# One block for attention, projection and routing, with the attention tiles kept in SBUF and a slot table of signed token numbers

## The chip, the core and the metric

One core of a Trainium2 chip runs one program. The metric is the device time of one execution in microseconds (us). Five engines work side by side, each through its own list of instructions, and are ordered only by semaphores: TensorE (PE in the profile, PEld for its weight loads) multiplies matrices into PSUM, VectorE (DVE) and ScalarE (ACT) do elementwise work, GpSimd (POOL) fills constants and issues the indirect DMAs, SyncE (SP) issues most of the plain DMAs.

## The reference, cut to what matters

The input x has 256 channels and 64 x 64 pixels, so 4096 positions.

```python
x = x + conv(ln_c(x))                 # ln_c normalises over the 256 channels
t = tokens(x)                         # [4096, 256]
t = t + ffn(ln_t(t))                  # ln_t normalises over the 256 channels

def conv(x):                          # 8 heads of 32 channels
    q, k, v = split(w_qkv @ x)        # each [8, 4096, 32]
    q, k = l2norm(q), l2norm(k)
    attn = softmax(q @ k.T * temperature)           # [8, 4096, 4096]
    out = (attn @ v).transpose(0, 2, 1, 3).reshape(b, 256, 64, 64)
    return w_proj @ out               # contracts the 256 rows of the reshaped tensor

def ffn(x):                           # 8 experts, 256 -> 1024 -> 256
    top_w, top_i = top_k(x @ Wg + bg, 2)
    w = softmax(top_w)
    return sum over e of w[e] * (gelu(x @ W1[e] + b1[e]) @ W2[e] + b2[e])
```

The reshape matters here: row c of the reshaped tensor holds the attention outputs of the 16 queries 16c to 16c + 15, each with its 256 numbers (head times 32 plus channel). The projection thus contracts over groups of queries, at a fixed place r among the 16, a fixed head and a fixed channel.

## The kernel before

There are five stages, each in a block of its own; a block ends when all engines have reached its end.

`qkv_phase` normalises x over the channels, makes q, k and v with split high and low parts, stores q and k to DRAM (`qk_dram`) and keeps v in SBUF (`v_sb`). The change doesn't touch it, except that the host hands it x in another order.

`attention_phase` (L476) walks 16 pairs of a head and a half of the queries (2048), and in each 32 tiles of 128 keys. TensorE forms scores (L593) and products with v (L605), ScalarE the exponentials (L688), VectorE adds up the probabilities in three groups (L728), which TensorE then sums over the partitions (L625). After each pair the output is copied, the denominators are turned (`turn_denominators`, L633) and inverted (L703), the output is turned (L640) and normalised into `out_tok` (L709). This follow-up stands some steps into the next pair; after the last pair it stands alone (L666 to L668, L694, L695, L734, L735). Head h+1 is loaded while head h is worked on, into one half of `k_rows` and `q_rows` each (index h % 2). At the end SP stores `out_tok` to DRAM as `attn` (L567, L571).

A small block makes an identity matrix (L1511). `project_phase` (L738) loops over 8 blocks of 512 tokens: SP loads a block of `attn` and of x (L805, L806); TensorE projects (L868); VectorE adds x (L941), takes the statistics (L946, L951), and with ScalarE's root (L912) normalises the tokens (L959); the sum goes to `out` and the tokens to `tok` (L812, L815). TensorE turns the tokens (L880), ScalarE copies them (L918), TensorE multiplies by the gate weights (L891), VectorE adds the gate's bias (L969). At the end the first expert's weights are split (L926, L976).

`route_phase` (L989) ranks all 32 token tiles at once on VectorE (L1120 to L1130), counts with two matmuls how many tokens of an expert stand ahead of each (L1090, L1091), and works out each pair's slot (L1139 to L1166). Then it builds the slot table: a slot has a row (one of 128) and a column (one of 82), each of the 64 pair tiles gives a one-hot row matrix and one-hot columns that carry the token number (ScalarE, L1082) and the weight (VectorE, L1183), and 64 fp32 matmuls add them up (L1097). From this come `gather_idx`, `scatter_idx` and `slot_w`.

`expert_phase` (L1194) walks the experts' tiles of 256 slots. GpSimd copies two columns of numbers (L1298) and gathers 2 x 128 token rows (L1302), two tiles ahead; TensorE turns them (L1342); ScalarE and VectorE split them (L1395, L1446); TensorE does both layers (L1360, L1372) with Gelu (L1409) between; VectorE adds the bias (L1463) and multiplies by the weights (L1468), which it copied from `slot_w` (L1461); GpSimd scatters with addition (L1315). The next expert's weights are loaded (L1285, L1288) and split in an expert's first tile.

Of the kernel before, what the change touches and what calls it, by code (L numbers as in the profile page):

```python
# [1 line left out]

# [473 lines left out]
def attention_phase(nc, qk_dram, shift_dram, v_sb, k_rows, q_rows, attn_dram):  # L476
    QB = 4
    SB = HW // (QB * TB)
# [9 lines left out]
    TS = TB // P  # L488
# [19 lines left out]

    with ExitStack() as ctx:  # L509
        sb, ps, sem = allocators(nc, ctx)  # L510
        ones = sb("ones", [P, D], F32)
        probs = sb("probs", [P, NP, QB * TB], F32)
        group_sum = sb("group_sum", [P, 2, QB * TB], F32)
        ident = sb("ident2", [P, P], F32)
# [3 lines left out]
        out_tok = sb("out_tok", [P, KT, C], F32)  # L518
        ps_s = ps("ps_s", [P, NS, HQ], F32)
        ps_o = ps("ps_o", [P, TB], F32)  # L520
        ps_den = ps("ps_den", [P, TB], F32)
        even_loaded = sem("even_loaded")
        odd_loaded = sem("odd_loaded")
        consts_set = sem("consts_set")
        s_ready = sem("s_ready")
        exp_done = sem("exp_done")
        pv_done = sem("pv_done")
        add_done = sem("add_done")
        den_done = sem("den_done")
        o_copied = sem("o_copied")  # L530
        den_copied = sem("den_copied")
        den_turned = sem("den_turned")
        turned = sem("turned")
        rden_ready = sem("rden_ready")
        out_ready = sem("out_ready")
        out_stored = sem("out_stored")
        ident_set = sem("ident2_set")
        block = ctx.enter_context(nc.Block())

        head_loaded = [even_loaded, odd_loaded]  # L540
        LOADS = 6 * DMA
        attn_tok = attn_dram.rearrange("c (a n) -> (c a) n", n=C).rearrange("(k p) n -> p k n", p=P)
        out_sb = out_tok[:].rearrange("p (s j t) n -> p s t j n", s=SB, j=QB)

        @block.sync
        def _(sp):
            def load(h):
                u = h % 2
                for rows, part in ((0, 0), (D, 0), (2 * D, 1)):
                    sp.dma_start(k_rows[rows:rows + D, u].bitcast(F32),  # L550
                                 qk_dram[1, part, h * D:(h + 1) * D, :].bitcast(F32)).then_inc(head_loaded[u], DMA)
                sp.dma_start(q_rows[0:2 * D, u].bitcast(F32),
                             qk_dram[0, :, h * D:(h + 1) * D, :].bitcast(F32)).then_inc(head_loaded[u], DMA)
                sp.dma_start(q_rows[2 * D:3 * D, u].bitcast(F32),
                             qk_dram[0, 0, h * D:(h + 1) * D, :].bitcast(F32)).then_inc(head_loaded[u], DMA)
                sp.dma_start(q_rows[3 * D:3 * D + 1, u].bitcast(F32),
                             shift_dram[h:h + 1, :].bitcast(F32)).then_inc(head_loaded[u], DMA)

            load(1)
            for h in range(2, HEADS):  # L560
                sp.wait_ge(s_ready, HALVES * STEPS * (h - 1))
                load(h)

            early = slice(0, (HEADS - 2) * D)
            late = slice((HEADS - 2) * D, C)
            sp.wait_ge(out_ready, NSB - 2 * SB)
            sp.dma_start(attn_tok[:, :, early], out_tok[:, :, early]).then_inc(out_stored, DMA)  # L567
            for s in range(SB):
                sp.wait_ge(out_ready, NSB - SB + s + 1)
                tiles = slice(s * KT // SB, (s + 1) * KT // SB)  # L570
                sp.dma_start(attn_tok[:, tiles, late], out_tok[:, tiles, late]).then_inc(out_stored, DMA)  # L571
            sp.wait_ge(out_stored, DMA * (1 + SB))

        @block.gpsimd
        def _(pool):
            nc.gpsimd.memset(ident[:], 0.0).then_inc(ident_set, 1)
            pool.wait_ge(ident_set, 1)
            nc.gpsimd.affine_select(out=ident[:], in_=ident[:], compare_op=ALU.not_equal, fill=1.0, base=0,  # L578
                                    pattern=[[-1, P]], channel_multiplier=1).then_inc(ident_set, 1)
            pool.wait_ge(ident_set, 2)  # L580

        @block.tensor
        def _(pe):
            def scores(unit):
                m, half = unit // HALVES, unit % HALVES
                h, s, kt = m // STEPS, m // KT % SB, m % KT
                if h > 0 and m % STEPS == 0 and half == 0:
                    pe.wait_ge(head_loaded[h % 2], LOADS * ((h + 1) // 2))
                if unit >= NS:
                    pe.wait_ge(exp_done, unit - NS + 1)  # L590
                for j in range(HQ // TB):
# [3 lines left out]
                                          start=True, stop=True)  # L595
                mm.then_inc(s_ready, 1)

            def products(m):
                h, n, kt = m // STEPS, m // KT, m % KT
                if kt == 0 and n > 0:  # L600
                    pe.wait_ge(o_copied, n)
# [964 lines left out]
```

## Time and profile before

| | us |
|---|---|
| median of 3 runs | 1849.64 (1848.88 to 1850.21) |
| profiled execution | 1848.84 |
| its span, first to last instruction | 1847.1 |
| attention, first score to last product | 1112.5 |
| last product to first projection matmul | 21.0 |
| projection blocks | 59.1 |
| logits of the last blocks, ranking, slots | 30.6 |
| slot table | 25.4 |

The times of the stages are lengths of stretches that were cut at the starts and ends of instructions in the timeline. Busy time of an engine counts its instructions alone, not its waits. A wait is shown behind an instruction in square brackets, with what ended it.

### The profile page before, as it was taken

The numbers are of one execution on the slowest core, as the hardware profiler recorded it, in microseconds if no ns is written. First come the engines' busy times: TensorE is split into PE (matmuls) and PEld (weight loads), VectorE is DVE, ScalarE is ACT, GpSimd is POOL, SyncE is SP. The second block draws the span as 40 slices with busy tenths as digits, with TensorE's granted clock in tenths as the row PEclk, the third lists the DMA queues.
The fourth block names the chain that finished last, engine by engine and source line by source line (L and its number), as shares of the span: only waits on it lengthen the run. The fifth ranks groups of instructions, "written<-read, shape, count | busy, mean of one in ns | idle before, by whom it ended". The sixth has DMA issues, their size and how long they took to land. (4 is left out here: it accounts for less than half of the span.)

```text
span 1847.1 us, 30587 instructions
## 1 busy us (share of the span) xinstructions
PE 1746.7 (95%) x11484; PEld 1077.9 (58%) x11485; DVE 1465.4 (79%) x1225; ACT 1348.9 (73%) x1818; POOL 254.2 (14%) x245
## 2 busy tenths in 40 slices
PE   8979999999999999999999999994957999999997
PEld 6864444444444444444444444442847999999997
DVE  6867999999999999999999999994684535555543
ACT  4548889889889888888888888881245656665553
POOL 3000000000000000000000000000003555555554
PEclk9989999999999999999999999997968999999999
DMA  3663003003003003003004000005704334444222
GB/s 109 208 221 75 2 1 69 1 1 69 1 1 66 4 1 70 1 1 68 2 1 130 8 1 1 1 12 188 268 0 126 85 52 89 90 89 90 46 46 40
DMA packets 66044, 107.81 MB, mean 58 GB/s; under 512 B 11221, under 2 KB 45781, under 8 KB 64469
## 3 DMA queue, kind: packets, MB, share of 16 engines
q1 hardware_dynamic: 50860, 86.29, 15.8%
q0 software_dynamic: 14400, 19.93, 6.7%
q8 instruction: 64, 1.05, 0.3%
q10 hardware_dynamic: 688, 0.27, 0.1%
q14 instruction: 32, 0.26, 0.0%
HBM read 63.86 MB, written 39.45 MB: 56 GB/s over the span
## 5 line engine op out<-in xcount | busy, mean ns | idle before, releaser
L688 ACT ACTIVATE probs<-ps_s 128x1024 f32<-128x1024 f32 x1024 | 967.7, 1036 | 129.9 <-PE ps_s L593 126.8
L728 DVE TENSOR_TENSOR group_sum<-group_sum,probs 128x2048 f32<-128x2048 f32 x416 | 953.4, 2292 | 40.8 <-ACT probs L688 0.5
L593 PE MATMUL ps_s<-q_rows,k_rows 128*128 128x512 f32 x2048 | 594.9, 418 | 10.9 <-POOL ident L578 10.9
L593 PEld LDWEIGHTS ps_s<-q_rows,k_rows 128*128 128x128 f32 x2048 | 350.7, 188 | 372.9 <-ACT probs L688 303.1
L605 PE MATMUL ps_o<-probs,v_tokens 128*32 128x512 f32 x4096 | 513.0, 601 | 0.0
L1409 ACT ACTIVATE h_raw<-ps_h,b_cur 128x256 f32<-128x256 f32 x296 | 122.2, 463 | 150.2 <-PE ps_h L1360 148.4
L605 PEld LDWEIGHTS ps_o<-probs,v_tokens 128*32 128x32 f32 x4096 | 98.7, 108 | 222.7 <-issue 169.1
L1454 DVE TENSOR_TENSOR h_parts<-h_raw,h_parts 128x512 fp32r<-128x512 f32 x148 | 102.3, 692 | 129.0 <-ACT h_parts L1414 129.0
L1511 POOL MEMSET ident<- 128x128 f32 x1 | 0.2, 209 | 1125.1 <-POOLq L509 1125.1
L1315 POOL DMA_INDIRECT out<-y,s_cols x74 | 121.8, 1646 | 141.4 <-DVE y L1468 125.9
L1360 PE MATMUL ps_h<-xt_parts,w_first 128*128 128x256 f32 x960 | 117.0, 281 | 1.9 <-DVE xt_parts L1446 1.5
L1372 PE MATMUL ps_y<-w_first,h_parts 128*128 128x256 f32 x960 | 116.7, 281 | 0.0
L1360 PEld LDWEIGHTS ps_h<-xt_parts,w_first 128*128 128x128 f32 x960 | 114.7, 190 | 2.7 <-issue 2.7
L728 DVE TENSOR_TENSOR group_sum<-probs 128x2048 f32<-128x2048 f32 x48 | 109.7, 2286 | 5.8 <-ACT probs L688 5.7
L1372 PEld LDWEIGHTS ps_y<-w_first,h_parts 128*128 128x128 f32 x960 | 113.1, 189 | 0.0
L1372 PE MATMUL ps_y<-w_parts,h_parts 128*128 128x256 f32 x816 | 100.1, 282 | 0.0
L1302 POOL DMA_INDIRECT x_slots<-tok,g_cols x78 | 93.3, 1196 | 45.1 <-POOL g_cols L1298 33.0
L1414 ACT ACTIVATE h_parts<-h_raw 128x512 fp32r<-128x512 f32 x148 | 93.6, 632 | 7.6
L1360 PE MATMUL ps_h<-xt_parts,w_parts 128*128 128x256 f32 x816 | 98.8, 279 | 0.0
L1360 PEld LDWEIGHTS ps_h<-xt_parts,w_parts 128*128 128x128 f32 x816 | 97.1, 188 | 0.0
L1372 PEld LDWEIGHTS ps_y<-w_parts,h_parts 128*128 128x128 f32 x816 | 97.0, 189 | 0.0
L1463 DVE TENSOR_TENSOR y_bias<-ps_y,b_all 128x512 f32<-128x512 f32 x37 | 25.6, 691 | 83.8 <-PE ps_y L1372 83.7
(166 smaller groups left out, 1055.9 us busy)
## 6 DMA issues: line engine op xcount, KB each, us to landing
qk_parts<-parts SPq DMA_DIRECT2D x32, 512.0 KB, 3.7
w_raw<-W SPq DMA_DIRECT2D x16, 1024.0 KB, 5.7
k_rows<-qk_parts SPq DMA_DIRECT2D x21, 512.0 KB
q_rows<-qk_parts SPq DMA_DIRECT2D x7, 1024.0 KB
x_blk<-x SPq DMA_DIRECT2D x8, 512.0 KB, 3.7
a_blk<-attn SPq DMA_DIRECT2D x8, 512.0 KB, 5.4
x_blk<-x_rows SPq DMA_DIRECT2D x8, 512.0 KB, 6.5
out<-x_res SPq DMA_DIRECT2D x8, 512.0 KB, 7.2
```

The lines of the kernel that those rows point to most:

```text
L593: mm = nc.tensor.matmul(ps_s[:, unit % NS, j * TB:(j + 1) * TB], k_rows[:, h % 2, kt * P:(kt + 1) * P], q_rows[:, h % 2, q0:q0 + TB], star ...
L605: mm = nc.tensor.matmul(ps_o[j * D:(j + 1) * D, :], v_sb[:, kt, h * D:(h + 1) * D], probs[:, m % NP, j * TB:(j + 1) * TB], start=kt == 0, ...
L688: nc.scalar.activation(probs[:, m % NP, half * HQ:(half + 1) * HQ], ps_s[:, unit % NS], ACT.Exp).then_inc(exp_done, 1)
L728: nc.vector.tensor_tensor(group_sum[:, (NG * n + g) % 2], first, probs[:, m % NP], ALU.add).then_inc(add_done, 1)
L1302: nc.gpsimd.indirect_dma_start(out=x_slots[:, c], out_offset=None, in_=tok_dram[:, :], in_offset=bass.IndirectOffsetOnAxis(ap=g_cols[:, c: ...
L1315: nc.gpsimd.indirect_dma_start(out=acc_dram[:, :], out_offset=bass.IndirectOffsetOnAxis(ap=s_cols[:, c:c + 1], axis=0), in_=y[:, c], in_of ...
L1360: mm = nc.tensor.matmul(ps_h[:, jb, k], w1[u][:, a, c, j * P:(j + 1) * P], xt[:, b, c], start=n == 0, stop=n == CC * len(TERMS) - 1)
L1372: mm = nc.tensor.matmul(ps_y[:, s], h[:, a, j, s * P:(s + 1) * P], w2[u][:, b, j], start=j == 0 and n == 0 and s == 0, stop=j == HJ - 1 an ...
L1409: last = nc.scalar.activation(h_raw[:, jb % 2, k], ps_h[:, jb, k], ACT.Gelu, bias=b1_cur[:, u, j:j + 1])
L1414: nc.scalar.activation(h[:, HIGH, jb * PAIR:(jb + 1) * PAIR], h_raw[:, jb % 2], ACT.Copy).then_inc(h_high, 1)
L1454: nc.vector.tensor_tensor(h[:, LOW, jb * PAIR:(jb + 1) * PAIR], h_raw[:, jb % 2], h[:, HIGH, jb * PAIR:(jb + 1) * PAIR].bitcast(F32), ALU. ...
L1463: nc.vector.tensor_tensor(y_bias[:], ps_y[:], b2_all[:, bass.ds(e, 1)].to_broadcast([P, CH, C]), ALU.add).then_inc(bias_added, 1)
```

## The change

The host orders the 4096 positions by half of the queries, by r (0 to 15), and then by c, and orders the rows of x for the residual and the result to match. A tile of 128 queries then holds one r and 128 values of c, and a normalised and turned attention tile has those 128 values as partitions, so it is an operand of the projection as it stands. `out_all` keeps all of them in SBUF, 4 tiles by head and half; a block of the projection is one head. `attn` in DRAM goes.

Attention, projection and routing are in one block, `back_phase`; `attention` gives it functions for each engine. Tensors that are needed later lie over parts of `k_rows`, `q_rows` and `v_sb` that have been used up (`late_tensors`). The follow-up of the last attention pair is placed between the first blocks of the projection. The ranking runs in two parts, 28 token tiles and then 4. The slot table holds one number a slot, the token's number plus one, negative where the expert is the token's second choice; it is made with a tensor_scalar for the row and one for the column, for each of the 64 pair tiles, in groups of 4 through a ring of 16. The weights are stored in `tok` behind each token's 256 numbers, so the gather brings both, and the sign chooses one.

```diff
-def attention_phase(nc, qk_dram, shift_dram, v_sb, k_rows, q_rows, attn_dram):
+ROW = C + TOP_K
+def attention(nc, sem, psum, ident, ones, qk_dram, shift_dram, v_sb, k_rows, q_rows, probs, group_sum, out_raw,
+              den_raw, rden, out_all, marks):
...
-            products(KT * NSB - 1)
-            denominators(NSB - 1, 2)
-            turn_denominators(NSB - 1)
-            turn(NSB - 1)
+        products(KT * NSB - 1)
+        return (lambda: denominators(NSB - 1, 2), lambda: turn_denominators(NSB - 1), lambda: turn(NSB - 1))
...
+def back_phase(nc, x_rows, w_proj_t, Wg, bg, W1, b1, W2, b2, qk_dram, shift_dram, tok_dram, out_dram, v_sb, k_rows,
+               q_rows, late, ident, gather_idx, scatter_idx, slot_sel, tile_bounds):
...
+        @block.sync
+            attn_sync(sp)
...
+            sp.wait_ge(s_ready, units_of_head * (HEADS - 1))
+            sp.dma_start(w_proj[:], w_proj_t.rearrange("(c p) o -> p c o", p=P)).then_inc(w_proj_loaded, DMA)
...
+            for b in range(4):
+                load_x(b)
...
+            sp.wait_ge(pv_done, all_products)
+            sp.dma_start(w1_raw[:], W1[0].rearrange("(c p) h -> p c h", p=P)).then_inc(weights_loaded, DMA)
+            sp.dma_start(w2_raw[:], W2[0].rearrange("(j p) o -> p j o", p=P)).then_inc(weights_loaded, DMA)
+            for b in range(HEADS):
+                sp.wait_ge(res_ready, b + 1)
+                sp.dma_start(res_blocks[:, b], x_res[:, b % 2]).then_inc(res_stored[b % 2], DMA)
+                if b + 4 < HEADS:
+                    load_x(b + 4)
+                sp.wait_ge(tok_ready, b + 1)
+                sp.dma_start(tok_blocks[:, b, :, 0:C], x_tok[:, b % 2]).then_inc(tok_stored[b % 2], DMA)
+            sp.wait_ge(weight_ready, 1)
+            sp.dma_start(tok_tail, weight[:]).then_inc(weight_stored, DMA)
+            sp.wait_ge(weight_stored, DMA)
...
+        @block.tensor
+            last_denominators, last_turn_denominators, last_turn = attn_tensor(pe)
...
+                        mm = nc.tensor.matmul(ps_x[:, b % 2, s], out_all[:, c, b, s], w_proj[:, c],
+                                              start=c == 0, stop=c == CC - 1)
...
+            project(0)
+            last_denominators()
+            project(1)
+            last_turn_denominators()
+            turn(0)
+            project(2)
+            last_turn()
+            turn(1)
+            pe.wait_ge(o_copied, HEADS * SB)
+            gate(0)
+            for b in range(3, HEADS):
+                project(b)
+                turn(b - 1)
+                gate(b - 2)
+            gate(HEADS - 2)
+            turn(HEADS - 1)
+            gate(HEADS - 1)
...
+            for i in range(NP2):
+                if i % HOT == 0:
+                    pe.wait_ge(hot_ready, i // HOT + 1)
+                mm = nc.tensor.matmul(ps_tab[:], row_hot[:, i % RING], col_tok[:, i % RING], start=i == 0,
+                                      stop=i == NP2 - 1)
...
+        @block.vector
...
+            residual(0)
+            normalize(0)
+            residual(1)
+            normalize(1)
+            last_invert()
+            residual(2)
+            normalize(2)
+            last_norm()
+            add_bias(0)
+            for b in range(3, HEADS):
+                residual(b)
+                normalize(b)
+                add_bias(b - 2)
+                if 3 <= b < 7:
+                    split(b - 3)
+                if b == 4:
+                    constants()
+            add_bias(HEADS - 2)
+            dve.wait_ge(logits_ready, HEADS - 1)
+            choose(slice(0, NT - TS))
+            add_bias(HEADS - 1)
+            dve.wait_ge(logits_ready, HEADS)
+            choose(slice(NT - TS, NT))
...
+            for i in range(NP2):
+                if i % HOT == 0 and i >= RING:
+                    dve.wait_ge(hot_used, (i - RING) // HOT + 1)
+                nc.vector.tensor_scalar(row_hot[:, i % RING], iota_f[:], row_f[:, i:i + 1], None, ALU.is_equal)
+                last = nc.vector.tensor_scalar(col_tok[:, i % RING], iota_f[:, 0:N_COLS], col_f[:, i:i + 1],
+                                               tok_f[:, i // NT, i % NT:i % NT + 1], ALU.is_equal, ALU.mult)
+                if i % HOT == HOT - 1:
+                    last.then_inc(hot_ready, 1)
...
-        x_slots = sb("x_slots", [P, CH, C], F32)
+        x_slots = sb("x_slots", [P, CH, ROW], F32)
...
+            def gather(t, copies):
+
+                pool.wait_ge(xt_ready, START + t)
+                pool.wait_ge(w_taken, START + t)
+                nc.gpsimd.tensor_copy(g_cols[:], gather_idx[:, bass.ds(t * CH, CH)]).then_inc(g_copied, 1)
...
-            gather(0, first_copied, 1)
-            gather(1, second_copied, 1)
+            gather_by(gather_idx)
+            pool.wait_ge(xt_ready, START + 1)
+            pool.wait_ge(w_taken, START + 1)
+            gather_by(gather_idx[:, CH:2 * CH])
...
                 nc.vector.tensor_tensor(xt[:, LOW], ps_xt[:], xt[:, HIGH].bitcast(F32), ALU.subtract).then_inc(xt_low, 1)
+                dve.wait_ge(gathered, DMA * CH * (t + 1))
+                nc.vector.tensor_tensor(w_both[:], x_slots[:, :, C:ROW], slot_sel[:, bass.ds(t * CH, CH)], ALU.mult
+                                        ).then_inc(w_taken, 1)
+                dve.wait_ge(w_taken, START + t + 1)
+                nc.vector.tensor_tensor(w_next[:], w_both[:, :, 0], w_both[:, :, 1], ALU.add).then_inc(w_summed, 1)
...
+                dve.wait_ge(w_summed, t + 1)
+                nc.vector.tensor_copy(w_cols[:], w_next[:]).then_inc(w_copied, 1)
+                dve.wait_ge(w_copied, t + 1)
                 turned(t + 1)
...
-                nc.vector.tensor_copy(w_cols[:], slot_w[:, bass.ds(t * CH, CH)]).then_inc(w_copied, 1)
```

## Rows read from the trace of the kernel before

**Rows 1.** Stretches: length; PE, PEld, DVE, ACT, POOL busy; PE clock; DMA share, GB/s.

```profile
140.75:1253.22 1112.47, 1111.67 (x6640) 473.21 (x6640) 1065.87 (x494) 981.47 (x1055) 0.50 (x2) 1.00 0.10 24
1253.22:1274.23 21.01, 3.29 (x17) 1.62 (x17) 5.13 (x6) 1.20 (x2) 0.50 (x2) 0.61 0.32 95
1274.23:1333.30 59.07, 49.26 (x280) 43.79 (x280) 36.98 (x118) 10.82 (x16) 0.00 (x0) 0.90 0.92 314
1333.30:1363.85 30.55, 10.78 (x44) 9.76 (x44) 18.29 (x57) 6.13 (x5) 1.08 (x5) 0.50 0.05 17
1363.85:1389.23 25.38, 20.52 (x128) 19.64 (x128) 22.38 (x30) 17.11 (x64) 0.00 (x0) 0.87 0.00 1
```

**Rows 2.** Timeline, end of attention: start us, us, engine, line, operation, count, [idle before].

```profile
1237.90 19.06 DVE L728 TENSOR_TENSOR group_sum<-group_sum,probs 128x2048 f32<-128x2048 f32 x8
...
1250.45 2.77 PE L605 MATMUL ps_o<-probs,v_tokens 128*32 128x512 f32 x16
...
1261.48 0.69 DVE L709 TENSOR_TENSOR out_tok<-ps_den,rden 128x512 f32<-128x512 f32 x1 [1.27 <-PE ps_den L640]
1262.20 0.37 SPq L571 DMA_DIRECT2D attn<-out_tok  x1
```

**Rows 3.** Timeline, a projection block in the loop.

```profile
1303.43 1.22 DVE L941 TENSOR_TENSOR x_res<-ps_x,x_blk 128x1024 f32<-128x1024 f32 x1 [0.49 <-PE ps_x L868]
...
1304.38 1.02 ACT L918 ACTIVATE x_chan<-ps_t 128x1024 f32<-128x1024 f32 x1 [3.26 <-PE ps_t L880]
...
1307.15 1.38 DVE L959 TENSOR_SCALAR x_tok<-x_res,moments,rstd 128x256 f32<-128x256 f32 x4
...
1312.01 3.72 PE L868 MATMUL ps_x<-w_proj,a_blk 128*128 128x256 f32 x16
```

**Rows 4.** Timeline, last gates, end of ranking, end of slot table, first gather.

```profile
1333.31 1.97 PE L880 MATMUL ps_t<-ident,x_tok 128*128 128x128 f32 x8 [2.64 <-DVE x_tok L959]
...
1338.87 3.55 PE L891 MATMUL ps_g<-w_gate,x_chan 128*128 128x8 f32 x16 [0.38 <-DVE logits L969]
...
1353.97 0.42 DVE L1130 TENSOR_TENSOR both<-mask 128x256 f32<-128x256 f32 x1
...
1387.98 0.24 DVE L1186 COPY slot_w<-ps_tab 128x82 f32<-128x82 f32 x1 [2.93 <-PE ps_tab L1097]
...
1391.15 1.18 POOL L1302 DMA_INDIRECT x_slots<-tok,g_cols  x1 [0.97 <-POOL g_cols L1298]
```

**Rows 5.** Timeline near the start (two rows); group of L959: busy, mean ns, idle.

```profile
8.58 6.92 POOL L213 MEMSET k_rows<- 32x8192 f32 x1
...
13.08 2.69 DVE L399 TENSOR_SCALAR shift_rows<-shift_zero,shift_col 8x512 fp32r<-8x512 f32 x1
...
L959 DVE TENSOR_SCALAR x_tok<-x_res,moments,rstd 128x256 f32<-128x256 f32 x32 | 11.0, 407 | 0.6
```

**Rows 6.** Timeline of an expert tile; landing times of L1302; group of L1463.

```profile
1815.72 0.60 PE L1342 MATMUL ps_xt<-ident,x_slots 128*128 128x128 f32 x4
...
1816.50 0.38 POOL L1298 COPY g_cols<-gather_idx 128x2 uint32 x1 [0.30 <-PE ps_xt L1342]
...
1818.15 0.68 DVE L1446 TENSOR_TENSOR xt_parts<-ps_xt,xt_parts 128x512 fp32r<-128x512 f32 x1
...
1819.45 0.97 POOL L1302 DMA_INDIRECT x_slots<-tok,g_cols  x1 [0.30 <-issue]
...
1827.47 0.60 PE L1342 MATMUL ps_xt<-ident,x_slots 128*128 128x128 f32 x4
...
DMA to landing us min/median/max: 2.7/3.2/7.4
...
L1463 DVE TENSOR_TENSOR y_bias<-ps_y,b_all 128x512 f32<-128x512 f32 x37 | 25.6, 691 | 83.8 <-PE ps_y L1372 83.7
```

**Rows 7.** DMA issues: out<-in, queue, count, KB each, median us from issue to landing.

```profile
attn<-out_tok SPq DMA_DIRECT2D x2, 512.0 KB, 3.8
...
b_all<-b SPq DMA_DIRECT2D x1, 32.0 KB, 13.5
```

More of the change, by code:

```diff
@@ L1 @@
 from contextlib import ExitStack
+from dataclasses import dataclass
 import concourse.bass as bass
@@ L543, in attention_phase @@
[L543 to L572, printed above, removed]
@@ new lines, in back_phase @@
+        masked = sb("masked", [P, NT, E], F32)
+        mask = sb("mask", [P, TOP_K, NT, E], F32)
+        both = sb("both", [P, NT, E], F32R)
+        gap = sb("gap", [P, NT], F32)
+        e_gap = sb("e_gap", [P, NT], F32)
+        den = sb("den", [P, NT], F32)
+        weight = sb("weight", [P, NT, TOP_K], F32)
+        upto = sb("upto", [P, NT, E], F32)
+        over = sb("over", [P, E, MAX_OF_ONE], F32)
+        n_tiles = sb("n_tiles", [P, E], F32)
+        tile_end = sb("tile_end", [P, E], F32)
@@ new lines, in back_phase @@
+        base = sb("base", [P, E], F32)
+        pos = sb("pos", [P, NT, E], F32)
+        pick = sb("pick", [P, TOP_K, NT, E], F32)
+        slot = sb("slot", [P, NP2], F32)
+        slot_i = sb("slot_i", [P, NP2], I32)
+        col_i = sb("col_i", [P, NP2], I32)
+        row_i = sb("row_i", [P, NP2], I32)
+        col_f = sb("col_f", [P, NP2], F32)
+        row_f = sb("row_f", [P, NP2], F32)
+        row_hot = sb("row_hot", [P, RING, P], F32R)
+        col_tok = sb("col_tok", [P, RING, N_COLS], F32R)
@@ new lines, in split @@
+            def split(piece):
+                if piece == 0:
+                    act.wait_ge(weights_loaded, 2 * DMA)
+                n = piece % 2
+                if piece < 2:
+                    nc.scalar.activation(w1_first[:, HIGH, n], w1_raw[:, n], ACT.Copy).then_inc(weights_high, 1)
+                else:
+                    rows = slice(n * HJ // 2, (n + 1) * HJ // 2)
+                    nc.scalar.activation(w2_first[:, HIGH, rows], w2_raw[:, rows], ACT.Copy).then_inc(weights_high, 1)
@@ new lines, in normalize @@
+            def normalize(b):
+                u = b % 2
+                dve.wait_ge(std_ready, b + 1)
+                nc.vector.reciprocal(rstd[:], std[:]).then_inc(rstd_ready, 1)
+                dve.wait_ge(rstd_ready, b + 1)
+                if b >= 2:
+                    dve.wait_ge(tok_stored[u], DMA * (b // 2))
+                    dve.wait_ge(chan_ready, b - 1)
+                for s in range(TS):
+                    last = nc.vector.tensor_scalar(x_tok[:, u, s], x_res[:, u, s], moments[:, s, 0:1], rstd[:, s],
+                                                   ALU.subtract, ALU.mult)
+                last.then_inc(tok_ready, 1)
@@ L1534 @@
+        expert_phase(nc, W1, W2, tok_dram, out, ident, gather_idx, scatter_idx, slot_sel, tile_bounds, late)
 _OUT = "out"
```

1053 lines of the change are left out of this document (483 added, 570 removed).

## The prediction

> **What bounds the kernel now.** I read the profile in this order. First the busy time by stretch [rows 1]. In the attention stretch (1112 us) TensorE is busy for 1111.7 us at a granted clock of 1.00, and nothing in the change makes that stretch shorter or longer: the same matmuls, exponentials and sums are issued in the same order. The four stretches behind it, from the last probability product to the end of the routing, take 136 us, and in them no engine is busy throughout: 21 us before the first projection with 3.3 us of matmul, 59 us of projection, 31 us of logits and ranking at the low clock level (0.50, that is 1.2 GHz), 25 us for the slot table. Then the timeline around the end of attention [rows 2]: the last product ends at 1253.22, VectorE's sums at 1256.96, the last normalised tile at 1262.17, and only then does its store go out, to be loaded again by the projection. Then one steady projection block [rows 3] and the tail [rows 4]: what ends last there is a chain that passes between VectorE, ScalarE and TensorE. In the expert stage (37 tiles, one each 11.75 us) TensorE works back to back [rows 6]. So the change is worth what it takes out of those 136 us, less what it adds to the 37 tiles.
>
> **The change, part by part.** Times are on the axis of the profiled execution of before; each step starts when the last thing it waits for ends.
>
> **Attention feeds the projection.** A block of the projection is now one head, and its operands lie in SBUF. The weights and the first four x blocks are loaded during head 7, some 60 us ahead, under attention; without that cover a load costs the wait that now lies in the 21 us. TensorE can begin block 0 at 1253.25, 3.7 us a block [rows 3], while VectorE finishes its sums (1256.96). The remaining normalisation of the last two attention tiles is threaded between blocks. VectorE's block (residual, statistics, root, normalise) took 5.1 us, 1303.43 to 1308.53 [rows 3]: block 0 ends at 1257.0 + 5.1 = 1262.1, block 1 at 1267.2, block 2 at 1272.8 (it waits for its matmuls until 1267.7, and the last reciprocal stands ahead of it). The last attention tile (0.69 us [rows 2]) and a bias follow; block 3 waits for its matmuls until 1275.4 and ends at 1280.5. Blocks 4 to 7 have on VectorE 5.1 us, 0.2 us of bias and a quarter of the weight split (1024 columns, 1.2 us as L941 [rows 3]): 4 x 6.5, plus 1.7 us of constants and 0.3 us of waits, end 1308.5. TensorE's share of a block is 3.7 + 1.0 + 1.8 = 6.5 us, so it is next in line and doesn't stand far behind. In before the last block was normalised at 1333.26, shortly ahead of the transposes at 1333.31 [rows 4]. Gain so far 24.8 us.
>
> **The tail.** Now 28 of the 32 token tiles are ranked while the last block is transposed and gated. TensorE has a gap of about 3 us ahead of the last gates; in before the clock had fallen after a gap of 2.64 us, so that eight transposes took 1.97 us and sixteen gate matmuls 3.55 us [rows 4], and I take these prices; with the clock kept, 3 us come off. Gate 6 runs 1308.0 to 1311.5. The ranking is 12 operations; one of 256 columns took 0.42 us [rows 4], and 512 columns cost 0.53 us more from L709 to L941 [rows 2, 3], 1.04 ns a column, so one of 224 columns takes 0.39 us and the twelve 5.1 us with their semaphores: 1316.8. Beside it go transposes (to 1313.5), ScalarE's copy (1.02 us [rows 3]) and gate 7 (to 1318.1). Bias and twelve operations of 32 columns (0.22 us each) end at 1320.9. In before both masks were summed at 1354.39 [rows 4]: cumulative gain 33.5 us. The split of the expert weights and two block ends went out of this stretch.
>
> **From masks to slots.** Before 9.5 us, 1354.39 to 1363.85 [rows 1, 4]. Three operations go (0.46 + 0.46 + 0.2), four of 256 columns become two of 512 (0.4 less), and the two count matmuls, at the low clock in full fp32 before, are mostly done early (0.9 us, between 0 and 1.2): 7.0 us, end 1327.9, cumulative 35.9.
>
> **The slot table.** Before 24.1 us, 1363.85 to 1387.98 [rows 1, 4]; now 64 pairs of tensor_scalar on VectorE, each comparing one column of numbers, and ScalarE and the weight columns drop out. No such pair is in the trace. The nearest rows speak two ways [rows 5]: L959, with two per-partition scalars, runs four of 256 columns in 1.38 us, so one each (1.38 - 0.407) / 3 = 0.324 us, which is 1.04 ns a column and 0.06 us fixed; L399, with one such scalar, stood behind GpSimd's memset (its end 15.50) and ended at 15.77, 0.27 us for 512 columns, half of that per column. I take each for its own kind: row_hot has one scalar, 128 x 0.52 + 60 = 0.125 us; col_tok has two, 82 x 1.04 + 60 = 0.145 us. 64 x 0.27 = 17.2 us, and 1.0 us until TensorE's last four matmuls are in (before, VectorE waited 2.93 us for sixteen [rows 4]): 18.2 us, gain 5.9. The bounds are 14.5 us, both at half, and 32.1 us, if none overlaps the next and each pays the 0.14 us that L959's 407 ns hold beside its columns. The closing operations take 1.7 us instead of 1.25, since the sign of an entry has to be taken apart. End 1348.1, against 1389.23.
>
> The Trainium skill, "VectorE: DVE Perf Modes", section "Mode 2×_2P — use both read ports for one tensor", states that an fp32 tensor_scalar between SBUF tensors yields two results per cycle. L399 agrees with it and L959's 407 ns don't; by the rule for both the table would take 14.5 us and the kernel 1806 us.
>
> **First gather.** It takes its numbers straight from the table and needs no copy; before it was issued at 1391.15, 1.9 us after the table [rows 4], now some 1.0 us after, at 1349.1. Gain up to here 42 us. TensorE's clock is low at that point in both.
>
> **The expert tiles.** Rows of 1032 instead of 1024 bytes, with both weights of a token at their end; VectorE reads them and only then does GpSimd gather into the buffer again. This is an added wait: behind it on GpSimd's queue stand the column copy, two gathers and the scatter, and TensorE's next transpose waits for the gather. Before, GpSimd's copy began 0.8 us after the transposes' start (1815.72 to 1816.50); now it waits for ScalarE's and VectorE's split (end 1818.83) and two small operations, some 2.9 us later [rows 6]. The second gather then goes out at 1822.4 instead of 1819.45, lands 3.2 us later in the median, 1825.6, and the next transposes come at 1827.47 [rows 6]: hidden, with 1.9 us to spare. The scatter waits for y anyway. The longest landing, 7.4 us [rows 6], would give 2.3 us of stall; where the next expert's weights are being loaded (seven times) I take 0.25 us on average and 0.8 us for the second gather of all, which goes out later behind those loads: 2.5 us in total, between 0 and 17.
>
> **Weights to DRAM.** 4096 runs of 8 bytes on SP's queue, which the block's end waits for. They are issued at about 1322, and the table needs until 1348: 26 us of cover. Nearest rows [rows 7]: 2048 runs of 256 bytes landed in 3.8 us, so 7.6 us for 4096; 1024 runs of 32 bytes, queued behind two weight loads, in 13.5 us, so 54 us. The first is nearer, as SP's queue is empty by then: cost 0.
>
> **Sum.** 24.8 + 8.7 + 2.4 + 5.9 - 0.45 + 0.9 = 42.3 us, less 2.5: 39.8 us. The profiled execution took 1848.84 us (span 1847.1); its result is 1809.0 us. The median of three runs, 1849.64, is 0.8 us above it, inside what the runs differ by.
>
> **Rivals.**
> - The table at one column per step for both operations, as L959 ran: 64 x 0.335 = 21.5 us, 4.3 us more: 1813 us. For it: all of L959's 32 instructions. Chance 0.20.
> - Both at half, as L399: 1806 us. Against it: L959 again. 0.10.
> - The gather becomes late wherever weights are loaded: 7 x 2.3 us instead of 7 x 0.25: 1823 us. For it: the 7.4 us that landing took once; against it: loads and gathers seldom begin together. 0.10.
> - The 8-byte runs end last: at 54 us the block ends 28 us late, 1837 us. 0.04. The Trainium skill, "DMA: Bandwidth & Descriptors", section "Specifications", says that runs below 512 bytes are read, modified and written; no run here shows such small stores to DRAM.
> - The other side: every gather is late. The added wait leaves 1.9 us; for the loss to exceed the 42 us gained, 37 tiles must each stall 1.14 us, so the median landing would have to grow from 3.2 to 6.3 us with the odd row length. From there on it is slower than before: 1850 us and more. Against it: even the rows with a weight load beside them stay below 7.4 us at most. 0.03.
> - Neither counts if the projection doesn't start at 1253 because a load is late; the trace gives no reason.
>
> **How the numbers follow.** The forecast has 0.53, the rivals the rest. The low end is both operations at half (-2.7), the clock kept in the tail (-3.0) and no late gather (-2.5): 1801. The high end takes in late gathers, or the table at L959's price with some of them: 1824; above that lie the 8-byte runs, the table near its upper bound, and the slower case. A measurement of this kernel can tell 0.2%, 3.7 us, from no change. Faster 0.95, within 0.02, slower 0.03.
>
> **What would show it.** Right: projection matmuls within a microsecond of the last product; about 55 us from there to the last normalised block; 18 us of paired compares; first gather near 1349; tiles at 11.75 us. Wrong: transposes of tokens that wait for a DMA in the expert stage, a block end that waits for SP, TensorE at the low clock within the projection blocks (then 6.5 us become up to 13), or compares longer than 0.3 us a pair.

## The result, and the profile after

The changed kernel takes **1824.67 us** (median of 4 runs, 1824.49 to 1825.78) against 1849.26 us of before: ratio 0.9873, 95% interval 0.9856 to 0.989. That is 24.6 us less; 39.8 us were forecast, and the range (1801 to 1824) was missed by 0.7 us.

The stretches of the changed kernel, columns as in [rows 1]: from the first projection matmul to the last normalised block, tail, masks to slots, slot table, first gather, expert stage.

```profile
1251.25:1305.83 54.58, 47.63 (x298) 41.61 (x296) 47.15 (x136) 15.02 (x22) 1.08 (x5) 0.98 0.66 222
1305.83:1318.85 13.02, 9.54 (x42) 8.90 (x42) 7.25 (x27) 2.31 (x2) 0.00 (x0) 0.50 0.11 40
1318.85:1325.65 6.80, 0.61 (x2) 0.50 (x2) 6.01 (x30) 0.23 (x1) 0.00 (x0) 0.50 0.38 6
1325.65:1354.30 28.65, 17.23 (x64) 14.85 (x64) 27.48 (x129) 0.00 (x0) 0.00 (x0) 0.50 0.00 1
1354.30:1361.70 7.40, 0.00 (x0) 0.00 (x1) 1.63 (x8) 0.00 (x0) 2.14 (x2) 0.50 0.13 36
1361.70:1822.90 461.20, 443.88 (x3704) 441.99 (x3704) 224.44 (x429) 262.75 (x552) 218.91 (x224) 0.98 0.36 75
```

The 21 us without work behind attention are gone; the projection follows at once. What the forecast didn't have are two things. The slot table takes 28.65 us, more than the 24.1 us of before, and VectorE is busy for 27.48 of them. And from the first gather to the end of the span 465.5 us pass (1357.37 to 1822.9), against 455.95 us before (1391.15 [rows 4] to 1847.1).

The timeline of the changed kernel (columns as in [rows 2]) at the start of the projection, in the slot table and at the first gather:

```profile
1251.25 3.72 PE L945 MATMUL psum<-w_proj,out_all 128*128 128x256 f32 x16
...
1304.45 1.38 DVE L1074 TENSOR_SCALAR x_tok<-x_res,moments,rstd 128x256 f32<-128x256 f32 x4
...
1318.85 0.19 DVE L1137 TENSOR_TENSOR both<-mask 128x32 fp32r<-128x32 f32 x1
...
1326.08 0.28 DVE L1200 TENSOR_SCALAR row_hot<-iota_f,row_f 128x128 fp32r<-128x128 f32 x1
1326.28 0.32 DVE L1201 TENSOR_SCALAR col_tok<-iota_f,col_f,tok_f 128x82 fp32r<-128x82 f32 x1
1326.51 0.28 DVE L1200 TENSOR_SCALAR row_hot<-iota_f,row_f 128x128 fp32r<-128x128 f32 x1
...
1353.18 1.08 PE L996 MATMUL psum<-col_tok,row_hot 128*128 128x82 f32 x4 [0.64 <-DVE col_tok L1201]
1354.30 0.24 DVE L1206 TENSOR_SCALAR empty<-psum 128x82 f32<-128x82 f32 x1 [1.17 <-PE psum L996]
...
1357.37 1.17 POOL L1322 DMA_INDIRECT x_slots<-tok,gather_idx  x1 [83.85 <-issue]
```

A pair of compares goes from 1326.08 to 1326.51, 0.43 us, where 0.27 us were taken; 64 of them are 27.4 us, and TensorE's last four matmuls end 1.2 us later.

TensorE's timeline of one expert tile of the changed kernel, and the one tile whose transposes wait longest:

```profile
1504.53 0.66 PE L1372 MATMUL ps_xt<-ident,x_slots 128*128 128x128 f32 x4 [1.12 <-DMA x_slots<-tok,g_cols]
...
1648.67 0.60 PE L1372 MATMUL ps_xt<-ident,x_slots 128*128 128x128 f32 x4
1649.03 5.88 PE L1402 MATMUL ps_y<-w_parts,h_parts 128*128 128x256 f32 x48
1654.74 5.92 PE L1390 MATMUL ps_h<-xt_parts,w_parts 128*128 128x256 f32 x48
1660.50 0.60 PE L1372 MATMUL ps_xt<-ident,x_slots 128*128 128x128 f32 x4
```

From transposes to transposes 11.83 us pass, in other tiles 11.90 us; before it was 11.75 us [rows 6]. There is no wait in the tile at 1648.67: the same 96 matmuls at the same granted clock (1.00) follow each other more slowly, 48 in 5.71 and 48 in 5.76 us. From matmul to matmul it is 117 to 120 ns in this kernel; before it was 118 ns, and 113 ns in the tiles of the first expert, which took 11.34 us. Such a tile of the kernel before:

```profile
1429.04 0.60 PE L1342 MATMUL ps_xt<-ident,x_slots 128*128 128x128 f32 x4
1429.39 5.71 PE L1372 MATMUL ps_y<-w_first,h_parts 128*128 128x256 f32 x48
1434.94 5.61 PE L1360 MATMUL ps_h<-xt_parts,w_first 128*128 128x256 f32 x48
1440.38 0.60 PE L1342 MATMUL ps_xt<-ident,x_slots 128*128 128x128 f32 x4
```

### The profile page after: what moved, and what is told of

Its sections match the earlier page's. It is cut to its first block and busy times, and to the rows that moved or that the text cites. A ratio compares the mean times of both kernels' runs of the same rounds, so it can differ in the third digit from the quotient of the medians.

```text
span 1822.9 us, 30487 instructions
## 1 busy us (share of the span) xinstructions
PE 1745.0 (96%) x11420; PEld 1076.1 (59%) x11421; DVE 1477.4 (81%) x1419; ACT 1331.7 (73%) x1756; POOL 237.7 (13%) x242
## 5 line engine op out<-in xcount | busy, mean ns | idle before, releaser
L663 ACT ACTIVATE probs<-psum 128x1024 f32<-128x1024 f32 x1024 | 967.8, 1036 | 129.7 <-PE psum L571 122.4
L571 PE MATMUL psum<-q_rows,k_rows 128*128 128x512 f32 x2048 | 594.8, 418 | 11.0 <-POOL ident L919 10.9
L571 PEld LDWEIGHTS psum<-q_rows,k_rows 128*128 128x128 f32 x2048 | 350.7, 188 | 372.4 <-ACT probs L663 303.2
L583 PE MATMUL psum<-probs,v_tokens 128*32 128x512 f32 x4096 | 513.1, 601 | 0.0
L583 PEld LDWEIGHTS psum<-probs,v_tokens 128*32 128x32 f32 x4096 | 98.8, 109 | 222.9 <-issue 169.3
L1322 POOL DMA_INDIRECT x_slots<-tok,g_cols x74 | 75.8, 1024 | 42.3 <-POOL g_cols L1330 30.7
```

What stands on the lines that cost most here:

```text
L571: mm = nc.tensor.matmul(ps_s[:, unit % NS, j * TB:(j + 1) * TB], k_rows[:, h % 2, kt * P:(kt + 1) * P], q_rows[:, h % 2, q0:q0 + TB], star ...
L583: mm = nc.tensor.matmul(ps_o[j * D:(j + 1) * D, :], v_sb[:, kt, h * D:(h + 1) * D], probs[:, m % NP, j * TB:(j + 1) * TB], start=kt == 0, ...
L663: nc.scalar.activation(probs[:, m % NP, half * HQ:(half + 1) * HQ], ps_s[:, unit % NS], ACT.Exp).then_inc(exp_done, 1)
L1322: nc.gpsimd.indirect_dma_start(out=x_slots[:, c], out_offset=None, in_=tok_dram[:, :], in_offset=bass.IndirectOffsetOnAxis(ap=columns[:, c ...
```

## The experiments

Changed kernel means the kernel after the change; each run alters it alone, unless said otherwise. Times are medians of 4 runs (of 9 for the one built on before, of 5 for the last), ratios are to runs of the kernel before that were taken beside them. "Stage" is the time from the first gather to the end of the span, 465.5 us in the changed kernel.

### The price of the slot table

**Batched compares.** Eight pairs at a time by tensor_tensor, in groups of 8 through a ring of 24, and ScalarE multiplies by the token number (lines shortened):

```diff
-nc.vector.tensor_scalar(row_hot[:, i % RING], iota_f[:], row_f[:, i:i + 1], None, ALU.is_equal)
-nc.vector.tensor_scalar(col_tok[:, i % RING], iota_f[:, 0:N_COLS], col_f[:, i:i + 1], tok_f[...], ALU.is_equal, ALU.mult)
+nc.vector.tensor_tensor(col_hot[:, ring], iota(N_COLS), wide(col_f[:, at], N_COLS), ALU.is_equal)
+nc.vector.tensor_tensor(row_hot[:, ring], iota(P), wide(row_f[:, at], P), ALU.is_equal)
+nc.scalar.activation(col_tok[:, i % RING], col_hot[:, i % RING], ACT.Copy, scale=tok_f[...])
```

> The slot table by batched compares: VectorE compares 8 pairs at a time with tensor_tensor (columns and rows), ScalarE multiplies by the token number, one pair at a time; everything else as in the changed kernel, where the 64 pairs of tensor_scalar took 28.65 us. Theory 1 (each tensor_scalar with a pointer scalar pays a fixed price that batching spares): VectorE needs 8 x (1.215 + 0.832) = 16.4 us by the rows of before, ScalarE 0.83 + 64 x 0.267 = 17.9 us, then the last group of matmuls about 2.2 us: table about 20 us, total 8.5 us less, about 1816 us. Theory 2 (the table is bounded by the matmuls and their semaphores, not by the compares): the table stays at 27 to 29 us and the total at 1824 us.

1816.05 us, ratio 0.9832 (0.9809 to 0.9855); the table takes 19.3 us, 9.3 us less. Groups of the slot table's stretch in this run (busy us, mean ns | idle before; the column compares lie in the buffer of the x blocks):

```profile
L1046 ACT ACTIVATE col_tok<-x_blk,tok_f 128x82 fp32r<-128x82 f32 x64 | 16.3, 348 | 7.1 <-DVE x_blk L1221 7.1
L1223 DVE TENSOR_TENSOR row_hot<-iota_f,row_f 128x1024 fp32r<-128x1024 f32 x8 | 9.7, 1217 | 0.0
L1221 DVE TENSOR_TENSOR x_blk<-iota_f,col_f 128x656 f32<-128x656 f32 x8 | 6.7, 835 | 0.0
```

Theory 1 holds: the compares were the bound, not the matmuls. VectorE does the same 64 compares of 128 columns in 9.7 us, 0.15 us each, though a column of tensor_tensor costs 1.04 ns here ((1217 - 835) / (1024 - 656)).

**Wider compares**, to part the price of a column from that of an instruction:

```diff
-iota_f = sb("iota_f", [P, P], F32)
+iota_f = sb("iota_f", [P, 2 * P], F32)     # row_hot twice as wide, the matmul reads row_hot[:, i % RING, 0:P]
```

> The changed kernel with each row compare of the slot table over 256 numbers instead of 128 (the matmul still reads the first 128). 64 instructions become 128 columns longer. Theory 1a (a column costs 1.04 ns, as in the rows of before with two scalars, and the rest of the 0.428 us a pair is a fixed price): 64 x 0.133 = 8.5 us more, table 37 us, total about 1833 us, and the fixed price of a pair is 0.428 - 0.133 - 0.085 = 0.21 us. Theory 1b (half of that a column, as I took it for one scalar): 4.3 us more, table 33 us, about 1829 us, fixed price 0.28 us a pair.

```diff
-nc.vector.tensor_scalar(col_tok[:, i % RING], iota_f[:, 0:N_COLS], col_f[:, i:i + 1],
+nc.vector.tensor_scalar(col_tok[:, i % RING], iota_f[:, 0:2 * N_COLS], col_f[:, i:i + 1],     # col_tok twice as wide
```

> As the run with row compares over 256 numbers, but now the column compare with its product by the token number runs over 164 instead of 82 numbers (the matmul reads the first 82). Theory 1a (two scalars: one column a step, 1.04 ns, as I took it): 64 x 0.085 = 5.5 us more, about 1830 us, and the fixed price of this instruction is 0.230 - 0.085 = 0.145 us. Theory 1b (half of that, as the row compare has shown: 0.064 us for 128 columns): 2.7 us more, about 1827.3 us, fixed price 0.19 us.

1828.84 us (0.9893, 0.9872 to 0.9915) and 1828.46 us (0.9898, 0.9883 to 0.9914). The timelines, first of the double row compare, then of the double column compare:

```profile
1335.93 0.35 DVE L1200 TENSOR_SCALAR row_hot<-iota_f,row_f 128x256 fp32r<-128x256 f32 x1
1336.19 0.33 DVE L1201 TENSOR_SCALAR col_tok<-iota_f,col_f,tok_f 128x82 fp32r<-128x82 f32 x1
```

```profile
1336.17 0.36 DVE L1201 TENSOR_SCALAR col_tok<-iota_f,col_f,tok_f 128x164 fp32r<-128x164 f32 x1
1336.45 0.28 DVE L1200 TENSOR_SCALAR row_hot<-iota_f,row_f 128x128 fp32r<-128x128 f32 x1
```

The table grew by 4.27 us (to 32.92) and by 2.73 us (to 31.37): 0.067 us for 128 columns and 0.043 us for 82, both 0.52 ns a column. So theory 1b holds for both, also for the compare with two scalars, where I had taken 1.04 ns. What is left of 0.20 and 0.23 us is paid per instruction: **0.133 us with one scalar, 0.187 us with two**, 0.32 us a pair and 20.5 us of the 28.65 us. (The median of the second run is 3.8 us above the changed kernel's: its profiled execution also started the projection 1.3 us later and lost 1.5 us at the projection's end, neither of them part of the table.)

The Trainium skill, "VectorE: DVE Perf Modes", section "Mode 2×_2P — use both read ports for one tensor", gives such an operation two results a cycle; both runs agree in the price of a column. Its section "The TRN2 errata — SBUF-src ops pay a fixed extra latency per instruction" says that many small pieces pay that latency each. The 0.133 and 0.187 us are the whole fixed price here; how much of it is that latency, no run shows.

### The longer expert stage

**Weights read early.** Were the late gathers the cause?

```diff
+                    if jb == 2:      # after the third subtraction of the hidden layer
+                        ... w_cols <- w_next; dve.wait_ge(gathered, ...); w_both; w_next
                 turned(t + 1)        # no longer reads the weights
```

> VectorE reads the token weights out of the gathered rows after the third of its four hidden-layer subtractions instead of after the split of the transposed tokens, so that the next gather can go out some 2.2 us earlier; nothing else moves. Theory A (the expert stage got 9.6 us longer because the gathers go out later): the stage loses most of that again, total about 1816 us, and the matmul pitch returns to 118 ns. Theory B (the late gather costs only the two stalls of 1.1 us seen in the trace, the rest is a longer time from matmul to matmul with another cause): 2 to 3 us, total about 1822 us, pitch unchanged at 117 to 120 ns.

1824.01 us (0.9873, 0.9849 to 0.9896), not to be told from the changed kernel; the stage takes 463.5 us, 2.0 us less. The wait of the worst tile's transposes in this run:

```profile
1504.84 0.66 PE L1372 MATMUL ps_xt<-ident,x_slots 128*128 128x128 f32 x4 [0.18 <-DMA x_slots<-tok,g_cols]
```

1.12 us became 0.18 us, and the other such tile went from 0.85 to 0.21 us. The step stayed at 117 to 120 ns: theory B. The late gather costs some 2 us; the larger part of the 9.5 us has another cause.

**The place of the operands.** TensorE's program in this stage is the same in both kernels, and in the tiles compared so is its clock. What differs for TensorE is where the buffers lie. From the start of the second weight buffer to the transposed tokens there were 16384 + 16384 + 64 + 2048 bytes per partition (two weight buffers, the bias columns, the gathered rows): 34880, or 272 x 128 + 64. The gathered rows now hold 8 bytes more each, the tile is 2064 bytes, in the built program 2080: the distance is 34912, and its remainder to 128 went from 64 to 96. The distance from each weight buffer to its other operand has the same remainder. Eight runs move the buffers; no instruction changes.

```diff
 x_slots = sb("x_slots", [P, CH, ROW], F32)
+sb("pad", [P, 8], F32)             # 32 bytes; the later runs: 248 (992), 24 (96), 16 (64)
 xt = sb("xt_parts", [P, 2, CC, MT], F32R)
```

> 32 unused bytes per partition behind the gathered rows, so that the transposed tokens and the hidden layer lie 32 bytes further in SBUF, at the same remainder to 64 bytes as the weights, as in the kernel before. No instruction changes. Theory B1 (the matmuls run at 117 to 120 ns instead of 113 to 118 because their operands have moved against each other): the pitch returns to 113 to 118 ns, the tile to 11.75 us or less, total 5 to 7 us less, about 1818 us. Theory B2 (place does not matter): no change, 1824 to 1826 us.

```diff
+sb("pad32b", [P, 8], F32)          # besides the pad of the run before: behind tile_bounds, ahead of all later buffers
```

> As the run with 32 more bytes, and 32 further unused bytes ahead of all later buffers, so that weights, transposed tokens and hidden layer all start at a multiple of 64 bytes. Attention's row buffers move by 32 bytes too. Theory B1: if it is the place relative to 64 bytes that counts, the pitch differs from both 117 to 120 ns and 113 to 118 ns and is the shortest of the three; if only the place of the operands relative to each other counts, it equals that of the run with 32 more bytes. Theory B2: no change, 1824 to 1826 us.

1824.61 us (0.9877, 0.9853 to 0.9901) and 1824.36 us (0.9871, 0.9847 to 0.9895): no change in the time, though the steps were distributed otherwise (118.7 and 120.4 ns in place of 120.0 and 119.1, means over a product). I had tried the wrong period; the remainder to 128 was 0 in both. The next three settled it: 992 bytes by the pad of the first run; the buffers 16 KB lower, with the edit below; and the pad of 8 floats in the kernel before.

```diff
-sb("late_pad2", [P, HW], F32)      # in late_tensors, which the expert stage keeps
+sb("late_pad2", [P, HW], F32)      # in back_phase, which ends before the expert stage
```

> 992 unused bytes behind the gathered rows, so that the second weight buffer, the transposed tokens and the hidden layer stand to each other as in the kernel before, modulo 1024 bytes. The run with 32 bytes changed the single steps from matmul to matmul (118.7 and 120.4 to 121.7 ns in place of 120.0 and 119.1 to 120.4), but not the tile. Theory B1' (the longer step comes from where the operands lie against each other, modulo more than 64 bytes): with the second weight buffer, every second expert, the step is 113 to 118 ns as before, with the first one not necessarily; total 3 to 7 us less. Theory B2 (place of the operands does not set the tile): 11.83 to 11.90 us a tile, total 1824 to 1826 us.

> The unused 16 KB that closed the common region lie behind it in the stage before alone, so that the second weight buffer, the gathered rows, the transposed tokens and the hidden layer of the expert stage lie 16 KB lower; their places modulo 16 KB and all instructions are unchanged. Theory B1'' (absolute place in SBUF counts: in the changed kernel the transposed tokens lie above 128 KB, in the kernel before below): the step moves towards 113 to 118 ns, total 3 to 7 us less. Theory B2: no change, 1824 to 1826 us.

> The kernel before with 32 unused bytes behind the gathered rows: the transposed tokens and the hidden layer stand to the weights as in the changed kernel, modulo 64 bytes. Theory B1: its step from matmul to matmul goes from 113 to 118 ns to 117 to 120 ns and it becomes 3 to 7 us slower, 1852 to 1856 us. Theory B2: 1849 us, step unchanged.

With 992 bytes 1816.46 us (0.9827, 0.9805 to 0.9848), 8.2 us less; 16 KB lower 1825.82 us (0.9875, 0.9854 to 0.9896), nothing; **the kernel before with 32 unused bytes 1855.29 us, ratio 1.0037 (1.0027 to 1.0047)**, 6.5 us more. TensorE's timeline, first with 992 bytes (one tile of each of its two lengths), then of before with 32:

```profile
1644.47 0.66 PE L1373 MATMUL ps_xt<-ident,x_slots 128*128 128x128 f32 x4
1644.88 5.71 PE L1403 MATMUL ps_y<-w_parts,h_parts 128*128 128x256 f32 x48
1650.43 5.61 PE L1391 MATMUL ps_h<-xt_parts,w_parts 128*128 128x256 f32 x48
1655.88 0.60 PE L1373 MATMUL ps_xt<-ident,x_slots 128*128 128x128 f32 x4
...
1667.63 0.60 PE L1373 MATMUL ps_xt<-ident,x_slots 128*128 128x128 f32 x4
```

```profile
1656.37 0.60 PE L1343 MATMUL ps_xt<-ident,x_slots 128*128 128x128 f32 x4
1656.72 5.94 PE L1373 MATMUL ps_y<-w_first,h_parts 128*128 128x256 f32 x48
1662.51 5.92 PE L1361 MATMUL ps_h<-xt_parts,w_parts 128*128 128x256 f32 x48
1668.27 0.49 PE L1343 MATMUL ps_xt<-ident,x_slots 128*128 128x128 f32 x3
```

11.41 us (1644.47 to 1655.88) and 11.75 us with 992 bytes, the two lengths of before; 11.90 us in before with 32 bytes, as in the changed kernel. The stages: 456.2 us and 464.1 us, so the two kernels have changed places. (The run with 992 bytes still has the late gathers; it makes up for them with more tiles at the short length than before had.) Which distances are short, and whether the two products of a tile (first and second layer) follow their own operands, three more runs tell; the last puts its 96 bytes between the transposed tokens and the hidden layer:

> 96 unused bytes behind the gathered rows instead of 992. So far the distance from the second weight buffer to the transposed tokens, modulo 128 bytes, was 64 where the step from matmul to matmul was 113 to 118 ns (before, +992) and 96 or 0 where it was 117 to 122 ns (changed kernel, +32, 16 KB lower, before +32); here it is 64 again, but modulo 1024 it is 192 instead of 64. Theory C1 (128 bytes count): 113 to 118 ns, about 1816.5 us as with 992. Theory C2 (a longer period counts): 117 to 122 ns, about 1824.5 us.

> 64 unused bytes behind the gathered rows: the distance from the weights to the transposed tokens and the hidden layer, modulo 128 bytes, is 32, the one multiple of 32 not tried yet (64: 113 to 118 ns; 0 and 96: 117 to 122 ns). Theory D1 (only 64 is short): 117 to 122 ns, about 1824.5 us. Theory D2 (32 and 64 against 0 and 96): 113 to 118 ns, about 1817 us.

```diff
+sb("pad", [P, 24], F32)
 h_raw = sb("h_raw", [P, 2, PAIR, MT], F32)
```

> 96 unused bytes between the transposed tokens and the hidden layer: only the second product of a tile (hidden layer with second weights) gets the distance 64 modulo 128 bytes, the first one (first weights with transposed tokens) keeps 96. Theory E1 (each product has the step that its own two operands give): the second product runs at 113 to 118 ns, the first at 120 ns, and the tile lies between the two kinds, 11.55 to 11.85 us, total 1820 to 1823 us. Theory E2 (the longer of the two sets the pace of the whole tile): 11.83 to 11.90 us, 1824.5 us.

| distance modulo 128 | runs (total us) | stage, us | median step of a product, ns |
|---|---|---|---|
| 64 | before 1849.26; +992 1816.46; +96 1817.33 (0.9844, 0.9829 to 0.9859) | 456.0; 456.2; 457.7 | 113 to 118 |
| 96 | changed 1824.67; 16 KB lower 1825.82; before +32 1855.29 | 465.5; 465.9; 464.1 | 117 to 121 |
| 0 | +32 1824.61; both starts at 64 bytes 1824.36 | 464.7; 464.2 | 118 to 121 |
| 32 | +64 1824.54 (0.9867, 0.9851 to 0.9884) | 465.4 | 117 to 121 |
| 96 first product, 64 second | hidden layer +96 1825.53 (0.9871, 0.9855 to 0.9888) | 465.1 | 120 and 118 |

C1 and D1 hold: of the four remainders in steps of 32 bytes one is short. It is the distance and not the place of one operand: in the built programs the transposed tokens start at remainder 32 both in before (short) and in the changed kernel with 32 bytes (long), and the weights at remainder 32 in the changed kernel with 0 bytes (long) and with 96 and 992 (short).

The last run does not decide between E1 and E2. Its time is E2's, and its tile of 11.85 us lies at the upper end of E1's and inside E2's. Its steps can be E1's: the first product stayed at 120 ns, and the second came to an even 118, the longer of the two steps of the short distance. But in the changed kernel the second had 117 to 119 already.

```profile
1639.77 0.60 PE L1373 MATMUL ps_xt<-ident,x_slots 128*128 128x128 f32 x4
1640.12 5.90 PE L1403 MATMUL ps_y<-w_parts,h_parts 128*128 128x256 f32 x48
1645.86 5.92 PE L1391 MATMUL ps_h<-xt_parts,w_parts 128*128 128x256 f32 x48
1651.61 0.49 PE L1373 MATMUL ps_xt<-ident,x_slots 128*128 128x128 f32 x3
```

It does show that moving the hidden layer and all that lies behind it, with the transposed tokens left in place, gains nothing. What in the chip makes 64 bytes better is open, and so is why a kernel with the short distance changes between 113 and 118 ns from tile to tile.

### The tail, and all together

**Ranking late**, to test the cover that my step for the tail names:

```diff
-choose(slice(0, NT - TS))
 add_bias(HEADS - 1)
 dve.wait_ge(logits_ready, HEADS)
+choose(slice(0, NT - TS))
```

> The ranking of the first 28 token tiles is put behind the wait for the last logits, so that all 32 are ranked after the last gate; same operations. Theory T1 (my step for the tail: that ranking lies beside the last transposes, copy and gate): its 5.06 us (1309.90 to 1314.96 in the changed kernel's timeline) come onto the path, 1829.5 us. Theory T2 (the ranking, not the gate, ended last there): 0 to 1.5 us more, about 1825 us.

1831.4 us (0.9915, 0.9899 to 0.993), 6.7 us more. From the last block's normalisation to the first compare this run took 25.64 us (1308.28 to 1333.92), the changed kernel 21.2 us (1304.45 to 1325.65): 4.4 us, near T1. The rest of its profiled execution (1834.13 us) lies mostly ahead of that: the projection began 1.9 us later, and TensorE was at the low level already in the last blocks, which ended another 1.9 us later; the stage took some 1.2 us more. Columns as in [rows 1], the changed kernel first:

```profile
1290.00:1300.00 10.00, 8.83 (x55) 7.49 (x54) 8.77 (x29) 4.31 (x6) 0.00 (x0) 1.00 0.46 159
```

```profile
1290.00:1300.00 10.00, 8.93 (x47) 7.82 (x48) 8.90 (x27) 2.86 (x5) 0.00 (x0) 0.84 0.45 157
```

**Combined**: batched table, weights early, 992 bytes (the three edits above).

> Batched table, weights read early and 992 unused bytes together. If the three are independent: 1824.5 - 8.5 - 8.1 - 0.5 to 2 = 1806 to 1807.5 us. The early reading should be worth more here than alone, since with shorter matmuls the next transposes come sooner: the two stalls of some 1.4 us at the 12th and 20th tile of the run with 992 bytes should be gone. If two of them work on the same wait, less: 1808 to 1816 us.

**1803.21 us**, ratio 0.9768 (0.9754 to 0.9782), the fastest of all, 21.5 us under the changed kernel. Table and place alone would give 1824.67 - 8.6 - 8.2 = 1807.8, if they add up; that leaves 4.6 us for the early reading, worth 0.7 us alone, more than the 0.5 to 2 us expected. The stage shows 3.5 us of them: 452.7 us, against 456.2 us with the 992 bytes alone. No run has table and place without the early reading, so it is not shown that all of this is its doing. The stalls of the 12th and 20th tile are not quite gone, though:

```profile
1490.80 0.66 PE L1393 MATMUL ps_xt<-ident,x_slots 128*128 128x128 f32 x4 [0.62 <-DMA x_slots<-tok,g_cols]
```

## Why the prediction missed

The steps, from the first projection matmul on (forecast 1253.25, profiled 1251.25; the changed kernel's variants put it between 1250.7 and 1253.2, so the 2 us are no effect of the change):

| step | forecast | measured |
|---|---|---|
| first projection matmul to last normalised block | 55.3 | 54.6 |
| tail to both masks (sum) | 67.7 | 67.8 |
| masks to slot numbers (sum) | 74.7 | 74.4 |
| slot table | 18.2 | **28.65** |
| closing operations; then to the first gather | 1.7; 1.0 | 1.8; 1.3 |
| first gather to end of span | 458.5 | **465.5** |

- **Attention feeds the projection; the tail; masks to slots: right**, to within 0.8 us each. One thing was missed inside: ScalarE's table load for the root (1.28 us at 1258.39) stands on the path of block 0. That it doesn't show in the sum is partly luck: the last four blocks took 27.1 us where I had 28.0. The low clock in the tail was priced rightly (3.56 and 3.58 us for the gates, 1.95 us for transposes), and the cover of the early ranking is real (4.4 us).
- **The slot table: the term "64 x 0.27 = 17.2 us" failed, in its fixed price.** I split L959's 0.324 us from start to start into 256 columns at 1.04 ns and 60 ns an instruction. One size gives one number, and nothing in the row tells how much of it goes by columns. The runs with wider compares do: a column costs 0.52 ns with one scalar and with two (1.04 taken for two), an instruction 133 and 187 ns. By these prices L959 comes out as well, an estimate: 256 x 0.52 + 187 = 320 ns. So its row never spoke against half price a column, as I had read it; what it held was the dearer instruction. "Both at half", which I held as a rival at 1806 us, is true of the columns and gives 64 x 0.110 = 7.0 us; the other 20.5 us are fixed price, for which the rival had the same 60 ns. The 0.14 us that I used for the upper bound alone was near. The bounds of 14.5 and 32.1 us leave out the 1.0 us for the last matmuls; the measured compares, 27.4 us, lie inside. Error 10.4 us.
- **The expert tiles: "hidden, with 1.9 us to spare", 2.5 us in total, is about what the late gather costs** (2.0 us by the run with the early reading). I named the place (weight loads) but gave it to seven of them; two tiles stall by about 1 us. The step that failed is "tiles at 11.75 us": the wider rows moved every buffer behind them by 32 bytes, and the same matmuls then take 0.08 to 0.15 us more a tile, and 0.5 us more in the first expert. With the old remainder (992 bytes) the changed kernel is 8.2 us faster; with the new one before is 6.5 us slower. No step of the prediction asked where the operands lie.
- **Weights to DRAM: right.** The 8-byte runs landed 7.4 us after their issue at 1320.27 (7.6 us forecast), 26 us before the table's end.

The working puts the end of the table's operations at 1348.1; its own terms give 1347.8, and the sum goes by the terms. So the sum was 10.4 us short in the table and 7 us in the expert stage, and 2 us came from an attention that happened to end earlier: 1809.0 + 10.4 + 7.0 - 2.0 = 1824.4. The high end took in late gathers or a somewhat dearer table, not both a table 10 us longer and longer tiles.

## What to carry to other kernels

A row of one size is one number: it can't be split into a price a column and a price an instruction without a second size. Where many short operations are to be priced, take both splits as bounds, and where several fit into one instruction, batch them: here that took 9.3 of 28.65 us out. A change that makes a tile in SBUF a few bytes larger moves all that is allocated behind it: after it, look at the step from matmul to matmul of code that wasn't touched, and if it changed, try to move the operands by an unused tile. And try more than one period before saying that place doesn't matter.

## What was not expected of the hardware

- 32 bytes of distance between a matmul's two operands in SBUF were worth 6.5 us of 1849 (0.37%) in a kernel whose instructions were all the same; remainder 64 modulo 128 gave most tiles 11.34 to 11.75 us (113 to 118 ns from matmul to matmul), the other three 11.82 to 11.90 us (117 to 121 ns). The granted clock was 1.00 in the tiles compared.
- A tensor_scalar of 128 columns at 0.52 ns each costs 0.20 us, two thirds of it per instruction. The one with a second scalar and a second operation paid 0.05 us more (0.187 against 0.133); which of the two it pays for, no run tells.
- In five of the fourteen profiled executions of the changed kernel and its variants the granted TensorE clock between 1290 and 1300 us was 0.80 to 0.84, not 1.00, though TensorE was busy for 8.8 to 8.9 us of the 10 in all of them. In four of the five, 56.5 us passed from the first projection matmul to the last normalised block, in place of 54.5 to 54.7; in the fifth (weights read early) it was 54.8 us.
